# SiLU attention with values already times the output weights, and C rows spread by transfers, in an eight-core decoder kernel

## The diff under test

- The values are made turned (channels on partitions), and in five units at steps 5 to 9 multiplied by each head's output weights, which gives `vout`. A group's products of the SiLU weights with `vout` go straight into the output bank, over all heads; the copies by VectorE and the output products at a block's end are gone, and so are `vp`, `vrd0` and `oT`.
- The C rows are copied once for each block, stored to DRAM, and spread over the partitions by transfers into three buffers. The matmuls and ScalarE copies that did this are gone. Loads of later weights and the mask stand behind the first of these transfers.
- Of the last pair's products with C, GpSimd makes one and VectorE the other; the pair before starts with its first state.
- In the start, block 0 is scaled before block 1's moments, and the fillers are 12 and 6 where they were 10 and 1.
- The queries of block 0 come earlier, `project(1)` stands before the first scores, the remainder keys' scores take four products of 32 rows where two of 64 stood, GpSimd's fills wait for the scaling of block 1, and ScalarE's sums and shifts of the query weights move into the scans and between the groups.

```diff
-WARM_START, WARM_ROWS, WARM_COPY, WARM_NORM, WARM_GATHER = 10, 1, 2, 9, 4
+WARM_START, WARM_INNER, WARM_COPY, WARM_NORM, WARM_GATHER = 12, 6, 2, 9, 4
...
-C_BANK = 1
+C_BUFS = 3
+LAST_BUF = (NB * PAIRS - 1) % C_BUFS
...
-VALUE_BANK = (3, 5)
+VALUE_BANK = 1
+VALUE_AT = (5, 6, 7, 8, 9)
...
+SUMS = (0, 2, 4, 8)
+SUMS_AT = (9, 12)
...
+        vout = sb("vout", [P, 4, G, D])
+        vout_rest = sb("vout_rest", [P, G, D])
         att = sb("att", [P, 2, 5, S])
         weights = (att[:, 0], att[:, 1], room(hst, 6144, 5, S))
-        oT = sb("oT", [P, G, S])
+        vT = room(att, 0, G, KPAD)
...
+            def load(pk):
                 sp.dma_start(w[pk]["all"][:, :], pack_d[pk]).then_inc(s["ld_" + pk], 16)
+
+            for pk in ("first", "inner", "mixer", "xatt"):
+                load(pk)
                 if pk == "inner":
                     sp.dma_start(valid[:, :], valid_d).then_inc(s["ld_valid"], 16)
-                if pk == "mixer":
+
+
+            def store_rows(b):
+
+                sp.wait_ge(s["rows_copied"], b + 1)
+                sp.dma_start(c_dram[b], c_rows[:, :]).then_inc(s["rows_stored"], 16)
+
+            def spread_c(p):
+
+                b, i = divmod(p, PAIRS)
+                if i == 0:
+                    sp.wait_ge(s["rows_stored"], 16 * (b + 1))
+                if p >= C_BUFS:
+                    sp.wait_ge(s["hc_ready"], p - C_BUFS + 1)
+                sp.dma_start(cbc[:, p % C_BUFS].rearrange("p k t -> p (k t)"),
+                             c_dram[b, NS + 2 * i:NS + 2 * i + 2].rearrange("(o k) t -> o (k t)", o=1)
+                             .to_broadcast([P, 2 * S])).then_inc(s["c_ready%d" % (p % C_BUFS)], 16)
+
+            store_rows(0)
+            for p in range(C_BUFS):
+                spread_c(p)
+            for n, pk in enumerate(("soft", "moe0", "linatt", "moe1")):
+                load(pk)
+                if pk == "soft":
                     sp.dma_start(mask_i[:, 0, :, :], mask_d).then_inc(s["ld_mask"], 16)
                     sp.dma_start(mask_i[:, 1, :, :], maskr_d).then_inc(s["ld_mask"], 16)
-
-
+                spread_c(C_BUFS + n)
+            store_rows(1)
+            spread_c(C_BUFS + 4)
             sp.wait_ge(s["xk_low"], 1)
-            sp.wait_ge(s["kz_zeroed"], 2)
+            sp.wait_ge(s["kz_zeroed"], 1)
             for slot, (_, k) in enumerate(SLOTS):
+                spread_c(C_BUFS + 5 + slot)
...
             def weigh(p):
-                pool.wait_ge(s["h_ready"], 2 * p + 2)
-                pool.wait_ge(s["c_ready"], p + 1)
+                pool.wait_ge(s["h_ready"], 2 * p + (2 if p + 2 < NB * PAIRS else 1))
+                c_landed(pool, p)
                 if p >= 2:
                     pool.wait_ge(s["y_added"], p - 1)
                 i = p % PAIRS
                 if p + 2 == NB * PAIRS:
                     for k in range(2):
+                        pool.wait_ge(s["h_ready"], 2 * p + k + 1)
                         nc.gpsimd.tensor_tensor(hc[:, p % 2, k], hst[:, 2 * i + k],
-                                                cbc[:, p % 2, k:k + 1, :].to_broadcast([P, DH, S]),
+                                                cbc[:, p % C_BUFS, k:k + 1, :].to_broadcast([P, DH, S]),
                                                 ALU.mult).then_inc(s["first_hc_ready" if k == 0 else "hc_ready"], 1)
                     return
                 nc.gpsimd.tensor_tensor(hc[:, p % 2], hst[:, 2 * i:2 * i + 2],
-                                        cbc[:, p % 2].rearrange("p k (o t) -> p k o t", o=1)
+                                        cbc[:, p % C_BUFS].rearrange("p k (o t) -> p k o t", o=1)
                                         .to_broadcast([P, 2, DH, S]), ALU.mult).then_inc(s["hc_ready"], 1)
+
+            def end_weigh():
+
+                pool.wait_ge(s["h_ready"], 2 * NB * PAIRS - 1)
+                c_landed(pool, NB * PAIRS - 1)
+                pool.wait_ge(s["y_added"], NB * PAIRS - 2)
+                nc.gpsimd.tensor_tensor(hc[:, 1, 0], hst[:, NS - 2], cbc[:, LAST_BUF, 0:1, :].to_broadcast([P, DH, S]),
+                                        ALU.mult).then_inc(s["end_hc_ready0"], 1)
...
+                if p == PAIRS + 5:
+                    less_high_queries()
+                if p == PAIRS + 6:
+                    low_queries()
                 weigh(p)
+                if p == 1:
+                    mask_terms(0)
...
+            end_weigh()
             norm(1, 1)
+            pool.wait_ge(s["xn_ready"], at_ln(1, 1))
             nc.gpsimd.memset(tails[:, :, :, KR:32], 0.0).then_inc(s["pads_zeroed"], 1)
             nc.gpsimd.memset(vaug[:, :, :, :], 0.0).then_inc(s["zeroed"], 1)
             pool.wait_ge(s["zeroed"], 2)
             nc.gpsimd.memset(vaug[:, :, :, HD:HD + 1], 1.0).then_inc(s["zeroed"], 1)
+            mask_terms(1)
...
             moments(0, 0)
+            scaled(0, 0)
             moments(0, 1)
-            scaled(0, 0)
             scaled(0, 1)
...
-            for k in range(2):
-                v.tensor_tensor(hc[:, 1, k], hst[:, NS - 2 + k], cbc[:, 1, k:k + 1, :].to_broadcast([P, DH, S]),
-                                ALU.mult).then_inc(s["last_hc_ready"], 1)
+            v.tensor_tensor(hc[:, 1, 1], hst[:, NS - 1], cbc[:, LAST_BUF, 1:2, :].to_broadcast([P, DH, S]),
+                            ALU.mult).then_inc(s["end_hc_ready1"], 1)
...
-            def outputs(b, g):
-                dve.wait_ge(s["xo_psum"], G * b + g + 1)
-                if b:
-                    dve.wait_ge(s["x_out"], b)
-                v.tensor_copy(oT[:, g, :], ps[:, VALUE_BANK[g % 2], 0:S]).then_inc(s["xo_ready"], 1)
-
             def add_silu(b):
-                dve.wait_ge(s["x_out"], b + 1)
+                dve.wait_ge(s["xo_psum"], G * (b + 1))
...
+            def rows_copied(b):
+
+                act.wait_ge(s["ssm_psum"], b + 1)
+                if b == 0:
+                    act.wait_ge(s["rest_ready"], 1)
+                else:
+                    act.wait_ge(s["rows_stored"], 16)
+                a.copy(c_rows[:, :], ps[0:32, BC_BANK[b], 0:S]).then_inc(s["rows_copied"], 1)
...
-            def silu_value_rows():
-                for part in range(2):
-                    act.wait_ge(s["xv_psum"], part + 1)
-                    ins = a.copy(vp[:, part, :], ps[:, SILU_V_BANK[part], :])
+            def silu_values_turned():
+                for g in range(G):
+                    act.wait_ge(s["xv_psum"], g // 2 + 1)
+                    ins = a.activation(vT[:, g, :], ps[:, SILU_V_BANK[g // 2], g % 2 * KPAD:(g % 2 + 1) * KPAD],
+                                       ACT.Identity, bias=xa["bv"][:, g:g + 1])
                 ins.then_inc(s["xv_taken"], 1)
+
+            def silu_value_unit(u):
+
+                act.wait_ge(s["vo_psum"], u + 1)
+                to = vout[:, u] if u < 4 else vout_rest
+                a.copy(to.rearrange("p g d -> p (g d)"), ps[:, VALUE_BANK, :]).then_inc(s["vo_ready"], 1)
...
-            def rows_c(p):
-                act.wait_ge(s["c_psum"], p + 1)
-                if p >= 2:
-                    act.wait_ge(s["hc_ready"], p - 1)
-                a.copy(cbc[:, p % 2].rearrange("p k t -> p (k t)"), ps[:, C_BANK, :]).then_inc(s["c_ready"], 1)
...
+                        if b == 0 and (g, i) in ((0, 2), (1, 2)):
+                            query_shift(g)
                         if b == 0 and (g, i) == (2, 0):
                             xt_copy(1, 1)
                         if b == 0 and (g, i) == (3, 0):
                             high_queries(1)
                         if b == 0 and (g, i) == (3, 2):
-                            query_sums(1)
-                            query_shift(0)
-                            query_shift(1)
...
-            norm(0, 1)
-            keep_warm(WARM_ROWS, 0)
+            keep_warm(WARM_INNER, 0)
...
-            def rows_c(p):
-                if p >= 1:
-                    pe.wait_ge(s["c_ready"], p)
-                spread(C_BANK, p, NS, "c_psum")
-
             tap_rows(0)
+            norm(0, 1)
...
+            def silu_values_turned():
                 pe.wait_ge(s["relu_ready"], NB)
                 pe.wait_ge(s["rest_ready"], NB)
-                for part, rows in enumerate((xa["ctx"][:, 0:P], xa["ctxr"])):
-                    mm(ps[:, SILU_V_BANK[part], :], rows, xa["wv"], stop=False)
-                    mm(ps[:, SILU_V_BANK[part], :], m["causal"][0:1, :], xa["bv"][0:1, :],
-                       start=False).then_inc(s["xv_psum"], 1)
+                for g in range(G):
+                    ins = mm(ps[:, SILU_V_BANK[g // 2], g % 2 * KPAD:(g % 2 + 1) * KPAD], xa["wv"][:, tile_cols(g)],
+                             xa["ctx"], skip_group_check=True)
+                    if g % 2:
+                        ins.then_inc(s["xv_psum"], 1)
+
+            def silu_value_unit(u):
+
+                pe.wait_ge(s["xv_taken"], 1)
+                if u:
+                    pe.wait_ge(s["vo_ready"], u)
```

(103 more changed lines are left out.)

42 lines of the change are left out of this document (6 added, 36 removed).

## The program it belongs to

```python
# L0_attn: 256 inner channels, 16 states
deltaA = jnp.exp(delta[..., None] * A)
deltaB_u = delta[..., None] * B_ssm[:, :, None, :] * x_conv[..., None]
h = dA * h + dBu                           # for each token
y = jnp.einsum('bds,bs->bd', h, c)         # c: the C row of each state
y = (y + x_conv * D) * jax.nn.silu(z)
return y @ W_out.T
...
# L0_xattn: 16 heads of width 8, 154 keys
scores = jnp.einsum('bhqd,bhkd->bhqk', q, k) * SCALE
scores = jnp.where(mask == 0, NEG_INF, scores)
attn = jax.nn.silu(scores)                 # no sum over the keys to divide by
out = jnp.einsum('bhqk,bhkd->bhqd', attn, v)
out = out.transpose(0, 2, 1, 3).reshape(B, Sq, HIDDEN)
return out @ Wo.T
```

## Where the time went without the edit

| | |
|---|---|
| time, median of 3 | 193.27 us (192.64 to 193.63) |
| the profiled execution's own time | 193.06 us |
| its span, slowest core (core 2) | 191.2 us |
| spans of the eight cores | 187.2 to 191.2 us |
| TensorE (PE) busy | 164.3 us, 86% |
| VectorE (DVE) busy | 124.0 us, 65% |
| ScalarE (ACT) busy | 108.5 us, 57% |
| GpSimd (POOL) busy | 68.7 us, 36% |
| chain that ended last | PE 42%, DVE 24%, ACT 11%, issue 11%, POOL 8% |

### Its profile

How to read it: one execution, slowest core, us unless ns; L and a number is a source line. 1 busy time by engine, 2 the same in 40 slices (tenths; PEclk the granted TensorE clock), 3 DMA queues, 4 the chain that set the end, 5 groups by cost and what they waited for, 6 DMA issues and landing times.

```text
span 191.2 us, 2792 instructions; the slowest of 8 cores (187.2 to 191.2 us)
## 1 busy us (share of the span) xinstructions
PE 164.3 (86%) x923; PEld 97.2 (51%) x929; DVE 124.0 (65%) x275; ACT 108.5 (57%) x282; POOL 68.7 (36%) x72
## 2 busy tenths in 40 slices
PE   7799556798698979997969889989899998889992
PEld 2368422235355745542533744465357795346940
DVE  4557999999999999994344342437971015356345
ACT  3129996967867769895629466206745340148200
POOL 2111237749987988881230010002431000108010
PEclk9999988999999999999988999999999999999999
DMA  5899950000000000012002200000000000000000
GB/s 83 239 345 324 336 187 0 2 3 9 16 15 16 13 5 0 14 29 69 0 0 60 55 0 3 0 0 0 3 2 0 0 3 0 0 3 0 0 2 14
DMA packets 6894, 8.85 MB, mean 46 GB/s; under 512 B 2912, under 2 KB 5728, under 8 KB 6624
## 3 DMA queue, kind: packets, MB, share of 16 engines
q1 hardware_dynamic: 6880, 8.68, 15.4%
HBM read 7.24 MB, written 0.07 MB: 38 GB/s over the span
## 4 chain that ended last, share of the span: by engine, by line
PE 42%; DVE 24%; ACT 11%; issue 11%; POOL 8%; DMA 2%; POOLq 0%; SPq 0%; DVEq 0%; ACTq 0%
PE ps L1406 40%; DVE hst L743 8%; POOL hc L501 4%; ACT ps L1160 3%; DVE xn L606 2%; DMA x_res<-x 2%; PE ps L1414 1%; DVE dbu L728 1%; ACT hst L1293 1%; DVE relu_u L877 1%; DVE stat L591 1%; POOL att L356 1%; POOL rstd L409 1%; POOL masked L482 1%; DVE hc L958 1%
## 5 line engine op out<-in xcount | busy, mean ns | idle before, releaser
L501 POOL TENSOR_TENSOR hc<-hst,cbc 128x1024 f32<-128x1024 f32 x14 | 33.0, 2359 | 12.3 <-DVE hst L743 12.3
L409 POOL TENSOR_TENSOR rstd<-veps,mhalf 128x2 f32<-128x2 f32 x10 | 7.0, 704 | 79.5 <-DVE veps L601 79.5
L1406 PE MATMUL ps<-hc,w_first 128*128 128x512 f32 x64 | 31.5, 612 | 3.6 <-POOL hc L501 3.5
L1160 ACT ACTIVATE ps<-delta,acol 128x256 f32<-128x256 f32 x64 | 27.0, 471 | 4.4 <-DVE hst L743 4.3
L728 DVE TENSOR_TENSOR dbu<-du,ps 128x1024 f32<-128x1024 f32 x16 | 19.4, 1218 | 1.0
L743 DVE TENSOR_TENSOR_SCAN hst<-ps,hst,dbu 128x512 f32<-128x512 f32 x16 | 19.6, 1269 | 0.3 <-ACT ps L1160 0.3
L743 DVE TENSOR_TENSOR_SCAN hst<-ps,dbu 128x512 f32<-128x512 f32 x16 | 19.0, 1211 | 0.0
L1406 PEld LDWEIGHTS ps<-hc,w_first 128*128 128x128 f32 x64 | 11.1, 193 | 15.4 <-issue 7.9
L1406 PE MATMUL ps<-parts 128*128 128x512 bf16 x57 | 16.6, 428 | 1.7 <-DVE parts L614 1.2
L1406 PE MATMUL ps<-parts,pickb 128*128 128x256 bf16 x64 | 11.3, 283 | 5.5 <-ACT cbc L1173 5.5
L1305 ACT ACTIVATE att<-ps 128x512 f32<-128x512 f32 (+1 forms) x18 | 8.3, 526 | 6.8 <-PE ps L1406 6.8
(11 more groups left out here) (229 smaller groups left out, 335.7 us busy)
## 6 DMA issues: line engine op xcount, KB each, us to landing
w_soft<-pack_soft SPq DMA_DIRECT2D x1, 2060.0 KB, 16.5
w_xatt<-pack_xatt SPq DMA_DIRECT2D x1, 1041.0 KB, 10.4
q_slots<-qparts SPq DMA_DIRECT2D x16, 64.0 KB, 2.6
w_linatt<-pack_linatt SPq DMA_DIRECT2D x1, 897.0 KB, 18.6
w_moe<-pack_moe SPq DMA_DIRECT2D x1, 588.0 KB, 17.1
w_moe<-pack_moe SPq DMA_DIRECT2D x1, 580.0 KB, 19.3
w_mixer<-pack_mixer SPq DMA_DIRECT2D x1, 552.0 KB, 7.5
w_inner<-pack_inner SPq DMA_DIRECT2D x1, 512.0 KB, 5.3
```

The source lines that it names most:

```text
L409: nc.gpsimd.tensor_tensor(rstd[:, b, :], veps[:, b, :], mhalf[:, :], ALU.pow).then_inc(s["rstd_ready"], 1)
L501: nc.gpsimd.tensor_tensor(hc[:, p % 2], hst[:, 2 * i:2 * i + 2], cbc[:, p % 2].rearrange("p k (o t) -> p k o t", o=1) .to_broadcast([P, 2, ...
L1160: ins = a.activation(ps[:, DA_BANK[k], dh * S + dh:(dh + 1) * S], delta[:, b, dh, dh:S], ACT.Exp, scale=acol[:, dh, n:n + 1])
L1406: return nc.tensor.matmul(out, lhsT, rhs, start=start, stop=stop, **kw)
```

## Forecast, written ahead of the run

The prediction took TensorE to bound the attention part and VectorE the scans where the C rows change. Its terms, +5.3 (attention work) -3.5 (idle time back) -0.5 (scans), gave +1.3 us on 193.27: 194.5 us, range 191.2 to 197.0.

## On the chip

The kernel now needs 2.9% more time.

The changed kernel took 198.84 us (median of 4 runs, 198.66 to 198.92) where the kernel before took 193.2: a ratio of 1.029, 95% interval 1.0265 to 1.032. Its profiled execution took 198.92 us, with a span of 196.6 us on the slowest core (core 5).

The account below looks back on a forecast made before the run.

Parts of the forecast that it names:

- The scans: Scans: 32 spreading matmuls leave TensorE and 16 copies leave ScalarE, engines not setting the pace; 0.5 us gained.
- a collision of the same two engines in the attention: Attention, first block: 1.78 us idle before the norm's turn, behind a 1.98 us scaling during GpSimd's fill; recovery within 3.5 us.
- its worse end: Scans: TensorE, emptier there, falls to its lower clock; no separate size given.
- The start: Reordered start: nothing gained, as earlier work and more fillers may cancel.
- The attention: Attention: TensorE's work grows by about 5.3 us, against 3.5 us of idle time back in the first block.
- The products' price: Attention: new products 0.256 us each, eight groups 10.4 us more; less 4.1 us output products and two 0.52 us waits.
- The recovery: Attention, first block: 3.5 us back from idle stretches of 1.27 and 1.78 us; none in the second block.
- a separate gain: First attention block without gaps avoids the lower granted clock (0.93, 100 to 115 us): about 1.5 us, outside the main sum.
- The rival, 191.0 us: Lower clock avoided in first attention block, about 1.5 us; scans and start give 2 us more; 0.29 for faster by over 0.5%.

## Looking back

### Why the prediction was right in direction and wrong in size

The prediction said 194.5 us, 1.3 us slower, most likely slower; measured were 198.84, 5.6 us slower. The direction was right for the wrong reason: the prediction had the attention lose and the scans gain, and the attention came out level while the scans lost more than the whole. The main cause is what the change placed among the scans. With the mask conversion back at its old step and the value units left out, the kernel took 193.65 us, level with the 193.49 of the kernel before in the same job (ratio 1.0024, interval 0.9996 to 1.0051).

**The scans: said to gain 0.5 us, lost 6.75 us in the trace.** This is the step that failed. It counted what left the scans (32 spreading matmuls, 16 copies) and not what came.

- *Value units (products of the values with the output weights), 2.8 us.* The prediction noted that TensorE was busy 21.78 of 24 us in the second half of the scans, and should have read from this that it had about a tenth of its time to spare. The change put four units of about 1.1 us and one of 2.4 us into five steps that VectorE's work alone fills with 3.6 to 3.7 us each, and about 0.2 us a step had gone. Steps on TensorE, from one gather's start to the next, then took 3.91, 3.65, 3.95 and 6.17 us, the last holding the 2.4 us unit, the skip products and the gates. ScalarE, which works in program order, stood at each unit's copy until TensorE had made it, and the decays that VectorE's scans need stood behind the copy. The changed kernel without the units took 196.02 us where it took 198.84.
- *Mask conversion, 1.8 us.* Moved to step 1, it made GpSimd wait for the mask's load, now behind 2 MB of other weights, until 34.6 us, and then work 1.9 us. GpSimd's next product began 0.15 us before a VectorE operation with both inputs in SBUF, and that operation took 2.74 us where it takes 0.67. With the conversion back at step 9 it took 0.67, on every core, and the kernel 197.01 us. The prediction had read a collision of the same two engines in the attention, a scaling of 1.98 us beside a GpSimd fill, and counted its removal as a gain; it did not ask where else the change would bring the two engines together. The Trainium skill, "SBUF — State Buffer", section "Who interferes with whom", says that GpSimd and VectorE share a port pair as an exclusive lock, that a VectorE instruction with two SBUF inputs contends with a GpSimd instruction that reads SBUF, and that issue order decides which of the two blocks. The trace agrees: VectorE's operation was the later one and ended 0.55 us after GpSimd's product, while products and scans of VectorE with one input in PSUM kept their 1.22 us beside GpSimd's.
- *C rows by transfers, about 0.75 us.* These alone, put into the kernel before, took 194.27 us against 193.11 (ratio 1.0039). No product of GpSimd waited for a C row to land. On three of eight cores the scans did gain, 0.3 us where 0.5 was forecast; on the other five VectorE waited once for TensorE, 0.9 to 1.6 us, and lost more. The prediction named this as its worse end, TensorE emptier and at its lower clock, and the granted clock between 25 and 60 us did fall, from 0.95 to 0.89 in the mean of the cores and to 0.82 on the slowest. That the clock is the cause is not settled: in the changed kernel with both placements undone, issuing the spreading matmuls again, unread, took the wait away on all cores, but the time fell by only 0.3 us, within the noise, and the mean clock only rose from 0.89 to 0.91.

**The start: said to be worth nothing, worth 1.1 to 1.3 us.** With the old start and its fewer fillers the changed kernel took 200.17 us. The products of the first convolution took 3.62 us for eight passes on its slowest core, at a granted clock of 0.50, and 1.96 us with the new start, at 1.00; in the kernel before, six of the eight cores had them slow, in the changed one none. The prediction let earlier work and more fillers cancel; but the fillers ran while TensorE waited for its weights until 8.5 us, so they cost nothing, and the work behind them ran at nearly double the rate. With the old start TensorE had stood idle for 1.94 us ahead of the transposes; with the new one its longest wait there is 1.09 us. The Trainium skill, "TensorE: Matmul & The Clock Gate", section "HAM oscillation — how this bites in real kernels", describes a kernel in which TensorE waits for transfers and starts again at its lower clock each time; the slow products behind the wait agree with it. Which of the parts, the fillers or the order, gave the gain was not tried apart.

**The attention: said to be 1.8 us slower without the scans' part, came out level (+0.1 us).** Two things decide this, and both are told from the traces; no run undid them apart.

- *The products' price was mis-sized.* A new product was priced at 0.256 us by the old output products and measured 0.223. Eight groups of ten took 18.3 us where the eight old groups had taken 9.6, so 8.65 us more and not 10.4. Output products (3.9 us) and two waits (1.0 us) went, which leaves about 3.7 us, not 5.3.
- *The recovery was right in size and wrong in kind.* The prediction expected 3.5 us of idle time back in the first block, and 3.6 came, all in that block. But only 1.3 us of it are waits of TensorE (3.05 us before, 1.76 after) and 0.8 us the earlier end of the last scan products. The other 1.5 us are the lower clock that went: 3.2 us of work before, at a granted clock of 0.59, takes 1.7 us now. It stood on four cores of eight, the four that had set the time. The prediction had this as a separate gain, in its rival. Taken as one sum, its two errors in the attention were -1.6 us on the products and -0.1 on the recovery, and the second is so small by luck.

**The rival, 191.0 us,** needed the lower clock to go, about 1.5 us, and scans and start to give 2 us. The clock did go and gave its 1.5 us (0.93 to 1.00 between 100 and 115 us), and the start gave 1.1 to 1.3; the scans, which it had gaining, lost 6.75 us.

The sum by what was measured, from the ratios: -1.1 (start), +5.2 (mask conversion and units together; 2.0 and 3.0 apart), +0.75 (C rows), +0.1 (attention). That makes 4.95 of the 5.6 us. The rest of about 0.7 us was not isolated; the interval of each run's ratio reaches about half a microsecond to either side, and the attention's term is one trace against one.

### What to carry to other kernels

Price what a change adds to a stage as strictly as what it takes away, step by step and not over the stage: an engine with 2 us to spare in 24 has none in the step where four pieces of work meet. On an engine that works in program order, a copy that waits for a new product delays all that stands behind it, even when the engine itself has grown emptier. And before moving GpSimd work, list VectorE's operations with both inputs in SBUF near the new place: what the two do to each other counts more than how long either is busy. Last, read a stretch at the lower clock on every core: here it stood on half of them, and those were the ones that set the time.

### What the runs showed of the hardware

- VectorE's `scalar_tensor_tensor` of 512 columns with both inputs in SBUF took 0.67 us alone and 2.74 us when GpSimd's product of 2.34 us began 0.15 us earlier.
- Eight f32 passes of 256 columns took 3.62 us with 11 fillers ahead, at a granted clock of 0.50, and 1.96 us with 18, at 1.00. The cores of one program differ: 2.66 to 3.62 us on six of eight and 2.00 us on two in the kernel before. The clock column is not always to be trusted this early: on two of the eight it reads 1.00 from 9 to 13 us although the passes took 3.62 and 2.66 us, so the durations decide.
- Behind a wait of 1.78 us TensorE worked at a granted clock of 0.59 (98 to 102 us): a product of 512 bf16 columns took 0.63 us where it takes 0.38. All eight cores had this wait, and only four of them the lower clock after it (0.59 to 0.70). In the changed kernel, with a wait of 0.98 us in its place, no core had it.
- A spread of 2 KB from DRAM over 128 partitions landed 3.1 us after its issue at best, 3.5 in the median and 7.6 at worst. With traffic of 136 GB/s where 10 had been, and 64 where 13 had been, scans and GpSimd's products kept their durations (1.22 us and 2.36 us).
